# Regrouping the attention sums of a pre-norm transformer layer: the first head group alone, the other three by halves of the queries, and the first half's FFN at other places of the loop

## The chip, the cores and the metric

One Trainium2 chip, all eight of its cores, one program on each. A core takes half the tokens of one of the four batch entries as queries (512 of 1024) and writes the 512 x 128 rows of the result that belong to them; nothing is exchanged between cores. The metric is the device time in microseconds of the slowest core. The engines of a core are named as in the profile: PE (TensorE matmuls) with PEld (its weight loads), DVE (VectorE), ACT (ScalarE), POOL (GpSimd), SP (SyncE, which issues most DMAs).

## The reference

```
x = inputs                                   # (4, 1024, 128)
n = layernorm(x)
q = n * rotation, k = n * entangle, v = n    # 16 heads of 8 channels
x = x + softmax(q k^T / sqrt(8)) v
w(W) = W's ternary rounding per row, times the row's mean magnitude
h = layernorm(x) @ w(w_fc).T + gate * (layernorm(x) @ v.T @ fast_b.T @ u.T)
x = x + relu(h)^2 @ w(w_proj).T              # 128 -> 512 -> 128
```

## The kernel before, in words

**Heads, groups, blocks.** The 16 heads are four groups of four; PE computes the four heads of a group in the four 32-row strips of its array for the scores and in the four 32-column strips for the outputs. Scores lie transposed: keys on partitions (8 key tiles, `TILES`), the 512 queries along the free axis. Group 0 is done tile by tile ahead of the others. The rest of the work is cut in `OUTPUTS`, pairs of a group and of the query tiles taken: group 1 with all queries, then groups 2 and 3 with the first half of the queries (`PASSES[0]`), then both with the second half. `BLOCKS` (L110) lists 24 blocks of equal work, b = 0 to 23: eight of group 1 (one key tile, 512 queries) and four for each of the others (two key tiles, 256 queries). A block is four PSUM banks of scores.

**The loop (L755 to L767).** In iteration b, PE waits until the first of the two exps of block b is done, writes the scores of block b+1 (`score`, L616), does what `other_work(b)` (L710) has for this b, and multiplies the exps of block b-1 with the values into the output bank (`pv`, L630). ACT runs only exps there (L495), two for each block, 1024 columns each. `first_values` (L652) adds the products that were left over from the first group, by `BEHIND_TILE` and `BEHIND_BLOCK`; with group 1's first three blocks these are done in pieces of 256 queries (`PIECES`).

**Results.** PSUM bank 7 (`o_bank`) holds the sums. `RESULTS` (L68) says which outputs share the bank until VectorE reads it: groups 0 and 1 (result 0), groups 2 and 3 of the first half (result 1), of the second half (result 2). A head's 8 channels and its sum of weights take 9 of its 32 rows, at `VALUES_AT`. `evacuate(r)` (L1016) waits for the last product of result r and copies the bank to SBUF; PE transposes the copy (`transpose_output`, in the iterations `OUT_AT`); `add_attention(r)` (L1022) takes reciprocals, multiplies (one instruction per piece of channels), and adds the result to `centred` and to X. In `pv`, L640 and L641, the first product of an output that opens a result waits until the result before it has been copied: `pe.wait_ge(s_ev, FIRST_OUTPUTS.index(G))`.

**Other work in the loop.** At the iterations named in L148 to L159: four steps of a low-rank product (`LOW_RANK_AT`), two sets of weight transposes (`W_AT`), the transposes of the first query half for the FFN (`FFN_T_AT`) and its four hidden chunks (`FFN_H_AT`). All share PSUM bank 6, which `take_aux` (L523) hands on: each user waits for the reader of the one before.

**VectorE's order** is written out in L1098 to L1122 and is a plain sequence: row magnitudes and masks of the weights, the four copies of `low_rank_factors`, `evacuate(0)`, `add_attention(0)`, `centre_weights`, `copy_weights(0)`, `copy_weights(1)`, `evacuate(1)`, `add_attention(1)`, the first half's FFN, `evacuate(2)`, `add_attention(2)`, the second half's FFN. Each waits for its own semaphore, so each also waits for what stands ahead of it.

**Behind the loop (L768 to L794)** PE ends the products of block 23, projects the first half's FFN (`project(0, ...)`, four matmuls for each of two query tiles) around the transposes of result 2, transposes the second half's rows, and runs its four hidden matmuls and eight projections; ACT copies the transposed rows and clips the hidden ones at zero, DVE multiplies, ACT scales the first half's projections, POOL adds their rows and DVE the second half's, and three DMAs store the result.

Of the kernel before, what the change touches and what calls it, by code (L numbers as in the profile page):

```python
# [18 lines left out]
D = C // H  # L19
P = 128  # L20
OWN = B * T // CORES
TILES = T // P
# [3 lines left out]
QN = 2  # L26
QT_TILES = OT // QN
QW = OWN // QN
HG = 4
GROUPS = H // HG  # L30

HEADS = [(0, 7, 8, 15), (1, 2, 9, 10), (3, 4, 5, 6), (11, 12, 13, 14)]
# [14 lines left out]
VALUES = D + 1  # L47
MOVES_OF_FIRST = 16 * 2 * 3

ROUNDED_FROM = 5  # L50
VALUES_AT = [VALUES * (g % 2) for g in range(GROUPS)]
HID, RANK = 512, 16
HC = HID // P
EPS = 1e-5
# [6 lines left out]
ALL = range(OT)  # L61
PASSES = [range(QT_TILES * f, QT_TILES * (f + 1)) for f in range(QN)]

OUTPUTS = [(0, ALL), (1, ALL), (2, PASSES[0]), (3, PASSES[0]), (2, PASSES[1]), (3, PASSES[1])]
PER_RESULT = 2


RESULTS = [([OUTPUTS[G][0] for G in (first, first + 1)], OUTPUTS[first][1], first + 1) for first in range(0, len(OUTPUTS), PER_RESULT)]  # L68
FIRST_OUTPUTS = [last + 1 - PER_RESULT for _, _, last in RESULTS]


LATE_AT, LATE = D * HEADS[2][0], D * HG


def width_of(G):
# [52 lines left out]
FIRST_EXPS = [sum(len(first_runs(j)) for j in range(jt)) for jt in range(TILES + 1)]  # L128
# [5 lines left out]
def exps_of_blocks(b):  # L134

    return FIRST_EXPS[TILES] + (0 if b == 0 else len(first_runs(TILES)) + 2 * (b - 1))
# [8 lines left out]
UNSHIFTED = len(first_runs(0))  # L145


OUT_AT = [10, 17]  # L148
LOW_RANK_AT = [4, 6, 8, 9]


PIECES_OF_BLOCKS = 3
PIECES = [(0, 0, None)] + [(0, jt, half) for jt in range(1, TILES) for half in range(QN)]
PIECES += [(1, b, half) for b in range(PIECES_OF_BLOCKS) for half in range(QN)]
BEHIND_TILE = [0, 1, 1, 2, 1, 2, 2]
BEHIND_BLOCK = [2, 2, 2, 3, 3]
W_AT = [13, 15]
FFN_T_AT = 18
FFN_H_AT = [19, 20, 21, 22]  # L159
WARM_UP = [12, 2, 1, 2]  # L160


def build(nc, x_in, rot, ent, fast_b, w_fc, w_proj, u_in, v_in, gate, out):
    with ExitStack() as ctx:
# [21 lines left out]
        late_p = [b[:, 0:P] for b in (aux_ps, o_bank)]  # L186
# [106 lines left out]
        s_E = sem("s_exps")  # L293
# [16 lines left out]
        s_relu2 = sem("s_ffn_relu2")  # L310
        s_tail_relu = sem("s_tail_relu")
        s_fp = sem("s_ffn_projected")
        s_finv = sem("s_ffn_variance_inverse")
        s_scaled = sem("s_ffn_projected_scaled")
# [199 lines left out]
        def _(pe):  # L514
# [8 lines left out]
            def take_aux(reader):  # L523
                pe.wait_ge(*turn[0])
                turn[0] = reader
# [23 lines left out]
            for t in range(TILES):  # L549
                last = nc.tensor.matmul(sums_ps[:, H * t:H * (t + 1)], squares[:, P * t:P * (t + 1)], head_w[:, :],  # L550
                                        start=True, stop=True)
# [78 lines left out]
            def pv(G, jt, half=None):  # L630

                width, (g, tiles) = width_of(G), OUTPUTS[G]
                columns = slice(P * tiles[0], P * tiles[0] + width)
                of_unit = slice(0, width) if half is None else slice(QW * half, QW * (half + 1))
                if half is not None:
                    columns = of_unit
                if jt == 0 and half != 1 and G < GROUPS:
                    pe.wait_ge(s_v[g], 1)
                start, stop = jt == 0 and G in FIRST_OUTPUTS, jt == TILES - 1 and G in [last for _, _, last in RESULTS]
                if jt == 0 and G in FIRST_OUTPUTS[1:]:  # L640
                    pe.wait_ge(s_ev, FIRST_OUTPUTS.index(G))  # L641
                for h in range(HG):
                    at, i = PLACES[G, jt, h]
                    last = nc.tensor.matmul(o_bank[VW * h:VW * (h + 1), columns], V[:, jt, HG * g + h, :],  # L644
                                            E[:, at, width * i + of_unit.start:width * i + of_unit.stop],
                                            start=start, stop=stop, tile_position=(0, VW * h))
                if half != 0:
                    last.then_inc(s_pv, 1)

            pieces = iter(PIECES)  # L650

            def first_values(count):  # L652
                for _ in range(count):
                    G, jt, half = next(pieces)
                    pe.wait_ge(s_E, FIRST_EXPS[jt + 1] if G == 0 else exps_of_blocks(jt + 1))
                    pv(G, jt, half)

            def transpose_output(r, ps):
                for t in range(len(RESULTS[r][1])):
# [38 lines left out]
            def project(f, t, c, ps):  # L698
                return nc.tensor.matmul(ps, relu2[:, f, c, P * t:P * (t + 1)], W2[:, c, :], start=c == 0, stop=c == HC - 1)  # L699

            def hidden_chunk(c):

                if c % 2 == 0:
                    take_aux((s_relu, 1 + c // 2))
                pe.wait_ge(s_fTc, 1)
                last = hidden(0, c, aux_ps[:, QW * (c % 2):QW * (c % 2 + 1)])
                if c % 2 == 1:
                    last.then_inc(s_fc, 1)

            def other_work(n):  # L710
                if n in LOW_RANK_AT:
                    low_rank_step(LOW_RANK_AT.index(n))
                if n in OUT_AT:
                    r = OUT_AT.index(n)
                    pe.wait_ge(s_ev, r + 1)
                    take_aux((s_att, r + 1))
                    transpose_output(r, aux_ps)
                if n in W_AT:
                    transpose_weights(W_AT.index(n))
                if n == FFN_T_AT:  # L720
                    take_aux((s_fTc, 1))
                    ffn_transpose(0, ffn_ps)
                if n in FFN_H_AT:
                    hidden_chunk(FFN_H_AT.index(n))

            pe.wait_ge(s_flag, 1)
            general = pe.value_load(flag[0:1, 0:1], min_val=0, max_val=1)
# [27 lines left out]
            for b in range(len(BLOCKS)):  # L755

                pe.wait_ge(s_E, exps_of_blocks(b) + 1)
                if b < LAST_BLOCK:
                    score(b + 1)
                if b + 1 < len(BEHIND_BLOCK):  # L760
                    first_values(BEHIND_BLOCK[b + 1])
                other_work(b)
                if b > PIECES_OF_BLOCKS:
                    G, tiles = BLOCKS[b - 1]
                    pe.wait_ge(s_E, exps_of_blocks(b))
                    for jt in tiles:
                        pv(G, jt)  # L767
            G, tiles = BLOCKS[LAST_BLOCK]  # L768
# [1 line left out]
                pe.wait_ge(s_E, exps_of_blocks(LAST_BLOCK) + 2 * (i + 1))  # L770
                pv(G, jt)

            pe.wait_ge(s_relu2, 2)
            take_aux((s_scaled, QT_TILES))
            project(0, 0, 0, late_p[0])
            project(0, 0, 1, late_p[0])
            pe.wait_ge(s_ev, len(RESULTS))
            transpose_output(len(RESULTS) - 1, tail_att)
            project(0, 0, 2, late_p[0])
            project(0, 0, 3, late_p[0])  # L780
            project(0, 1, 0, late_p[1])
            project(0, 1, 1, late_p[1])
            ffn_transpose(1, tail_t)
            project(0, 1, 2, late_p[1])
            project(0, 1, 3, late_p[1]).then_inc(s_fp, 1)
            pe.wait_ge(s_fTc, 2)
            for c in range(HC):
                hidden(1, c, tail_h[c]).then_inc(s_fc, 1)
# [26 lines left out]
        def _(dve):  # L815
# [230 lines left out]
            def low_rank_factors():  # L1046
                dve.wait_ge(s_lt, 1)
                nc.vector.tensor_copy(uT[:, :], aux_ps[0:RANK, :]).then_inc(s_lr, 1)  # L1048
                dve.wait_ge(s_lw, 32)
                dve.wait_ge(s_lt, 2)  # L1050
                nc.vector.tensor_scalar(fbv[:, :], aux_ps[0:RANK, 0:C], gate_c[:, 0:1], None, ALU.mult).then_inc(s_lr, 1)
                for i, part in enumerate(LOW_RANK_PARTS):
                    dve.wait_ge(s_lt, 3 + i)
                    nc.vector.tensor_copy(low_rank[:, part, :].rearrange("p t c -> p (t c)"),  # L1054
                                          aux_ps[:, C * part.start:C * part.stop]).then_inc(s_lr, 1)

            def centre_weights():
                dve.wait_ge(s_tern, 1)
                dve.wait_ge(s_lr, 2 + len(LOW_RANK_PARTS))
                wc = Chain(dve, c_centre)  # L1060

                wc.link(nc.vector.tensor_tensor(out=wfc[:, :, :], in0=wfc[:, :, :], in1=low_rank[:, :, :], op=ALU.add))
                wc.link(nc.vector.tensor_reduce(wsum[:, :], wfc[:, :, :], AX_X, ALU.add))
                nc.vector.scalar_tensor_tensor(out=wfc[:, :, :], in0=wsum[:, :].rearrange("p (t o) -> p t o", o=1).to_broadcast([P, HC, C]),
                                               scalar=-1.0 / C, in1=wfc[:, :, :], op0=ALU.mult, op1=ALU.add).then_inc(s_w1, 1)
# [31 lines left out]

            row_magnitudes()  # L1098
            weight_masks()
            low_rank_factors()  # L1100
            evacuate(0)
            add_attention(0)
            centre_weights()
            copy_weights(0)
            copy_weights(1)
# [46 lines left out]
```

## Time and profile before

| | |
|---|---|
| median of 3 runs | 88.34 us (88.2 to 88.78) |
| the profiled execution's own time | 88.31 us |
| span of its slowest core (core 1) | 86.6 us; 1.7 us of the time lie outside the span |
| spans of the eight cores | 84.7 to 86.6 us |
| busy, core 1 | PE 73.5 (85%), ACT 69.3 (80%), DVE 39.5 (46%), PEld 34.5 (40%), POOL 19.7 (23%) |

An execution of 88.31 us was profiled, and the page shows its slowest core. Stretches in which engines wait show as gaps in their rows; a row's bracket gives the idle time ahead of it and what ended it. Each fp32 matmul appears as two records (x8 for four matmuls), one of the rounded fp32r type as one.

### The profile page before, as it was taken

To read this page: it belongs to the slowest core of one execution; us is meant where nothing else is said; L and a number is where in the kernel's file an instruction comes from. 1 tells how busy PE (TensorE), PEld (TensorE's weight loads), DVE (VectorE), ACT (ScalarE), POOL (GpSimd) and SP (SyncE) were. 2 spreads that over 40 slices of the span, in tenths; PEclk is the share of its full clock that TensorE was granted. 3 is DMA by queue.
4 is the path that set the end of the run, shared out by engine and by line. 5 is a ranking of instruction groups with operands and counts; after the bars stand their busy time and mean duration, and the time that the engine had idled before them with its cause. 6 is when DMAs were issued, how large, how long until landed. Compare 5 with 4: busy or idle time off the path is not lost.

```text
span 86.6 us, 1942 instructions; the slowest of 8 cores (84.7 to 86.6 us)
## 1 busy us (share of the span) xinstructions
PE 73.5 (85%) x794; PEld 34.5 (40%) x794; DVE 39.5 (46%) x116; ACT 69.3 (80%) x84; POOL 19.7 (23%) x40
## 2 busy tenths in 40 slices
PE   2979766899787968999986899899999999999970
PEld 1324411223233324432243453455544554567960
DVE  4798999999800000030113159430346251628550
ACT  2978409999999999999999484999999999901630
POOL 5585030192999970000000000000000000000030
PEclk9999999999999999999999858999999999999999
DMA  0738100169979797810000000000000000000004
GB/s 0 243 46 153 71 0 11 26 95 146 138 152 137 214 140 100 152 24 0 8 0 0 0 0 0 8 0 0 0 8 0 0 0 0 8 0 0 0 0 121
DMA packets 4123, 4.33 MB, mean 50 GB/s; under 512 B 1536, under 2 KB 3088, under 8 KB 4112
## 3 DMA queue, kind: packets, MB, share of 16 engines
q1 hardware_dynamic: 3680, 3.85, 24.9%
q10 hardware_dynamic: 432, 0.33, 1.1%
q8 instruction: 8, 0.13, 0.6%
q14 instruction: 3, 0.02, 0.1%
HBM read 1.09 MB, written 0.26 MB: 16 GB/s over the span
## 4 chain that ended last, share of the span: by engine, by line
ACT 36%; PE 32%; DVE 11%; DMA 7%; SPq 4%; POOL 3%; issue 2%; DVEq 0%
ACT E L495 36%; PE psum L644 13%; PE psum L625 6%; PE psum L696 5%; SPq L383 4%; DMA QT<-QS 4%; DMA X<-in_x 3%; POOL rstd L429 3%; PE psum L699 3%; PE psum L660 2%; DVE K L915 1%; DVE KS L940 1%; PE psum L674 1%; PE psum L692 1%; DVE bn L824 1%
## 5 line engine op out<-in xcount | busy, mean ns | idle before, releaser
L495 ACT ACTIVATE E<-psum 128x1024 f32<-128x1024 f32 (+2 forms) x66 | 57.9, 1013 | 3.1 <-PE psum L625 2.7
L644 PE MATMUL psum<-E,V 128*32 128x256 f32 (+1 forms) x464 | 34.7, 416 | 1.2 <-DVE o_sb L1020 1.2
L644 PEld LDWEIGHTS psum<-E,V 128*32 128x32 f32 x464 | 12.3, 110 | 14.5 <-issue 5.1
L625 PE MATMUL psum<-QT,KT 32*128 32x256 f32 (+1 forms) x160 | 12.4, 366 | 2.9 <-ACT E L495 1.7
L625 PEld LDWEIGHTS psum<-QT,KT 32*128 32x128 f32 x160 | 6.5, 185 | 16.1 <-ACT E L495 14.9
L465 POOL TENSOR_TENSOR y<-projected,X 128x256 f32<-128x256 f32 x1 | 0.7, 729 | 51.0 <-ACT projected L507 51.0
L518 PE MATMUL psum<-warm 128*128 128x512 bf16 x17 | 6.0, 494 | 1.5 <-DVE warm L817 1.5
L1048 DVE COPY uT<-psum 16x512 f32<-16x512 f32 x1 | 0.7, 679 | 14.4 <-PE psum L668 14.4
L559 PE MATMUL psum<-Q_with_shift,K 32*128 32x512 f32 x32 | 4.6, 640 | 1.3 <-ACT E L495 1.2
L696 PE MATMUL psum<-fT,W 128*128 128x256 f32 x16 | 4.8, 412 | 0.0
L495 ACT ACTIVATE E<-psum,shift_all 128x512 f32<-128x512 f32 (+1 forms) x2 | 2.1, 1110 | 3.2 <-PE psum L732 3.2
L699 PE MATMUL psum<-W,relu 128*128 128x128 f32 x32 | 4.3, 278 | 0.0
L699 PEld LDWEIGHTS psum<-W,relu 128*128 128x128 f32 x32 | 4.0, 191 | 0.5 <-issue 0.4
L443 POOL COPY V<-XN 128x128 f32<-128x128 f32 (+1 forms) x6 | 2.0, 378 | 8.5 <-DVE QS L949 4.7
L1086 DVE TENSOR_SCALAR relu<-psum 128x512 f32<-128x512 f32 x2 | 1.4, 692 | 5.4 <-PE psum L696 5.4
L1081 DVE COPY W<-psum 128x512 f32<-128x512 f32 x2 | 1.4, 692 | 5.0 <-PE psum L685 5.0
L518 PEld LDWEIGHTS psum<-warm 128*128 128x128 bf16 x17 | 2.0, 125 | 4.0 <-issue 2.2
L499 ACT COPY fT<-psum 128x256 f32<-128x256 f32 x1 | 0.4, 372 | 3.8 <-PE psum L692 3.8
L460 POOL TENSOR_TENSOR w_above<-w_above,w_below 128x512 f32<-128x512 f32 x2 | 2.9, 1464 | 1.7 <-DVE w_below L1012 1.7
L429 POOL TENSOR_TENSOR rstd<-var,neg_half 128x2 f32<-128x2 f32 x4 | 2.7, 700 | 1.4 <-DVE var L836 1.4
L1054 DVE COPY low_rank<-psum 128x256 f32<-128x256 f32 x2 | 0.8, 425 | 4.8 <-PE psum L674 4.8
L696 PEld LDWEIGHTS psum<-fT,W 128*128 128x128 f32 x16 | 2.6, 189 | 0.9 <-ACT fT L499 0.2
(115 smaller groups left out, 79.8 us busy)
## 6 DMA issues: line engine op xcount, KB each, us to landing
KT<-KS SPq DMA_DIRECT2D x6, 256.0 KB, 4.7
QT<-QS SPq DMA_DIRECT2D x7, 128.0 KB, 4.4
X<-in_x SPq DMA_DIRECT2D x2, 128.0 KB, 3.0
X<-in_x ACTq DMA_DIRECT2D x2, 128.0 KB, 3.2
w_fc<-in_L_ffn_w_fc SPq DMA_DIRECT2D x1, 256.0 KB, 4.4
w_proj<-in_L_ffn_w_proj SPq DMA_DIRECT2D x1, 256.0 KB, 5.2
QT<-QS SPq DMA_DIRECT2D x2, 64.0 KB
out<-y SPq DMA_DIRECT2D x1, 128.0 KB, 1.8
```

The costliest lines, as they stand in the source:

```text
L383: sp.dma_start(rows[QUAD_ROWS * i:QUAD_ROWS * (i + n), :].bitcast(F32), places[c:c + n * D, :, :].bitcast(F32)).then_inc(s_moved[0], 16)
L429: nc.gpsimd.tensor_tensor(out=rstd[:, tiles], in0=var[:, tiles], in1=neg_half[:, 0:STEP], op=ALU.pow).then_inc(s_rstd, 1)
L443: last = nc.gpsimd.tensor_copy(V[:, :, HG * g:HG * (g + 1), :][:, :, slots, at:at + D], channels)
L460: nc.gpsimd.tensor_tensor(out=o, in0=x, in1=z, op=op).then_inc(s_step, 1)
L495: nc.scalar.activation(E[:, at:at + banks, columns], scores[:, :, columns], ACT.Exp, bias=shift_all[:, 0:1] if n < UNSHIFTED else 0.0).the ...
L518: nc.tensor.matmul(ps, warm[:, 0:P], warm[:, :], start=True, stop=True)
L559: last = nc.tensor.matmul(bank(at), K0[rows, P * jt:P * (jt + 1)], queries[rows, :], start=True, stop=True, tile_position=(QUAD_ROWS * h, 0))
L625: last = nc.tensor.matmul(bank(block_banks(b)[h])[:, width * i:width * (i + 1)], KT[rows, g - 1, P * jt:P * (jt + 1)], QT[rows, g, P * q[0 ...
L644: last = nc.tensor.matmul(o_bank[VW * h:VW * (h + 1), columns], V[:, jt, HG * g + h, :], E[:, at, width * i + of_unit.start:width * i + of ...
L660: last = nc.tensor.transpose(ps[:, P * t:P * (t + 1)], o_sb[r % 2][:, P * t:P * (t + 1)], ident[:, :])
L696: return nc.tensor.matmul(ps, W1[:, P * c:P * (c + 1)], fT[:, f, :], start=True, stop=True)
L699: return nc.tensor.matmul(ps, relu2[:, f, c, P * t:P * (t + 1)], W2[:, c, :], start=c == 0, stop=c == HC - 1)
```

## The change

Group 0 has a result of its own (all queries). Groups 1, 2 and 3 share a result, once for the first half of the queries and once for the second, so that `OUTPUTS` has seven entries and `BLOCKS` again 24: b = 0 to 11 are groups 1, 2, 3 of the first half, b = 12 to 23 those of the second. `VALUES_AT` gives each of the three its own rows. `OUT_AT`, `LOW_RANK_AT`, `W_AT`, `FFN_T_AT` and `FFN_H_AT` name other iterations. Two further iterations (`FFN_P_AT`) project the first query tile, which goes from the part behind the loop. In VectorE's order `low_rank_factors` goes behind `add_attention(0)`. The pieces of group 1 go.

```diff
-VALUES_AT = [VALUES * (g % 2) for g in range(GROUPS)]
+VALUES_AT = [0] + [VALUES * g for g in range(GROUPS - 1)]
-OUTPUTS = [(0, ALL), (1, ALL), (2, PASSES[0]), (3, PASSES[0]), (2, PASSES[1]), (3, PASSES[1])]
-PER_RESULT = 2
-RESULTS = [([OUTPUTS[G][0] for G in (first, first + 1)], OUTPUTS[first][1], first + 1) for first in range(0, len(OUTPUTS), PER_RESULT)]
-FIRST_OUTPUTS = [last + 1 - PER_RESULT for _, _, last in RESULTS]
-LATE_AT, LATE = D * HEADS[2][0], D * HG
+OUTPUTS = [(0, ALL)] + [(g, tiles) for tiles in PASSES for g in range(1, GROUPS)]
+RESULTS = [([0], ALL, 0)] + [(list(range(1, GROUPS)), tiles, (GROUPS - 1) * (f + 1)) for f, tiles in enumerate(PASSES)]
+FIRST_OUTPUTS = [0] + [last + 1 for _, _, last in RESULTS[:-1]]
+LATE_AT, LATE = D * HEADS[1][0], P // 2 - 2 * D
...
-OUT_AT = [10, 17]
-LOW_RANK_AT = [4, 6, 8, 9]
-PIECES_OF_BLOCKS = 3
-PIECES = [(0, 0, None)] + [(0, jt, half) for jt in range(1, TILES) for half in range(QN)]
-PIECES += [(1, b, half) for b in range(PIECES_OF_BLOCKS) for half in range(QN)]
-BEHIND_TILE = [0, 1, 1, 2, 1, 2, 2]
-BEHIND_BLOCK = [2, 2, 2, 3, 3]
-W_AT = [13, 15]
-FFN_T_AT = 18
-FFN_H_AT = [19, 20, 21, 22]
+OUT_AT = [2, 14]
+LOW_RANK_AT = [4, 5, 7, 8]
+PIECES = [(0, None)] + [(jt, half) for jt in range(1, TILES) for half in range(QN)]
+BEHIND_TILE = [0, 1, 1, 2, 2, 3, 2]
+BEHIND_BLOCK = [2, 2]
+W_AT = [11, 13]
+FFN_T_AT = 16
+FFN_H_AT = [17, 18, 19, 20]
+FFN_P_AT = [21, 22]
...
-                start, stop = jt == 0 and G in FIRST_OUTPUTS, jt == TILES - 1 and G in [last for _, _, last in RESULTS]
+                start, stop = jt == 0 and G in FIRST_OUTPUTS, jt == TILES - 1 and half != 0 and G in [last for _, _, last in RESULTS]
...
-                    G, jt, half = next(pieces)
-                    pe.wait_ge(s_E, FIRST_EXPS[jt + 1] if G == 0 else exps_of_blocks(jt + 1))
-                    pv(G, jt, half)
+                    jt, half = next(pieces)
+                    pe.wait_ge(s_E, FIRST_EXPS[jt + 1])
+                    pv(0, jt, half)
...
+                if n in FFN_P_AT:
+                    i = FFN_P_AT.index(n)
+                    if i == 0:
+                        pe.wait_ge(s_relu2, 2)
+                        take_aux((s_scaled, 1))
+                    for c in range(HC)[HC // 2 * i:HC // 2 * (i + 1)]:
+                        project(0, 0, c, late_p[0])
...
-                if b > PIECES_OF_BLOCKS:
+                if b > 0:
...
-            pe.wait_ge(s_relu2, 2)
-            take_aux((s_scaled, QT_TILES))
-            project(0, 0, 0, late_p[0])
-            project(0, 0, 1, late_p[0])
             pe.wait_ge(s_ev, len(RESULTS))
             transpose_output(len(RESULTS) - 1, tail_att)
-            project(0, 0, 2, late_p[0])
-            project(0, 0, 3, late_p[0])
-            project(0, 1, 0, late_p[1])
-            project(0, 1, 1, late_p[1])
+            for c in range(HC):
+                last = project(0, 1, c, late_p[1])
+            last.then_inc(s_fp, 1)
             ffn_transpose(1, tail_t)
-            project(0, 1, 2, late_p[1])
-            project(0, 1, 3, late_p[1]).then_inc(s_fp, 1)
...
             weight_masks()
-            low_rank_factors()
             evacuate(0)
             add_attention(0)
+            low_rank_factors()
             centre_weights()
             copy_weights(0)
             copy_weights(1)
```

## Rows read from the trace of the kernel before

**Rows 1.** Spans and granted TensorE clock by core.

```profile
core 1: 86.6 us, clock 0.980
core 2: 85.9 us, clock 1.000
```

**Rows 2.** The chain of waits of core 1: start, us, what.

```profile
22.69 21.27 ACT E L495 x24
...
63.37 0.51 PE psum L625 x8
...
74.38 2.73 PE psum L644 x48
```

**Rows 3.** Timeline of core 3 at the loop's stall: start, us, engine, instruction, [idle before].

```profile
45.50 0.51 PE L625 MATMUL psum<-QT,KT 32*128 32x256 f32 x8
...
46.48 0.42 DVE L1054 COPY low_rank<-psum 128x256 f32<-128x256 f32 x1 [1.45 <-PE psum L674]
46.83 0.68 DVE L1020 COPY o_sb<-psum 128x512 f32<-128x512 f32 x1
...
47.65 1.07 PE L644 MATMUL psum<-E,V 128*32 128x256 f32 x16 [1.21 <-DVE o_sb L1020]
...
49.21 7.63 ACT L495 ACTIVATE E<-psum 128x1024 f32<-128x1024 f32 x8 [1.05 <-PE psum L625]
```

**Rows 4.** Timeline of core 3, iteration 13: the first weight transposes.

```profile
54.59 0.66 PE L685 MATMUL psum<-ident,w_fc 128*128 128x128 f32 x4
...
55.17 1.07 PE L644 MATMUL psum<-E,V 128*32 128x256 f32 x16
55.28 0.69 DVE L1081 COPY W<-psum 128x512 f32<-128x512 f32 x1 [1.11 <-PE psum L685]
```

**Rows 5.** Timeline of core 1, iterations 20 to 22.

```profile
69.54 0.70 PE L696 MATMUL psum<-fT,W 128*128 128x256 f32 x2
70.17 1.07 PE L644 MATMUL psum<-E,V 128*32 128x256 f32 x16
...
71.01 0.69 DVE L1088 TENSOR_TENSOR relu<-relu 128x512 f32<-128x512 f32 x1
...
71.17 0.51 PE L625 MATMUL psum<-QT,KT 32*128 32x256 f32 x8
...
73.24 0.51 PE L625 MATMUL psum<-QT,KT 32*128 32x256 f32 x8
```

**Rows 6.** Timeline of core 1, the end: from the last copy of the sums on.

```profile
77.18 0.42 DVE L1020 COPY o_sb<-psum 128x256 f32<-128x256 f32 x1 [1.34 <-PE psum L644]
...
77.66 0.44 PE L660 MATMUL psum<-ident,o_sb 128*128 128x128 f32 x2
...
77.93 1.06 PE L699 MATMUL psum<-W,relu 128*128 128x128 f32 x8
...
78.43 0.36 DVE L1036 TENSOR_TENSOR att<-psum,rden 128x64 f32<-128x64 f32 x2
78.82 0.29 DVE L1044 TENSOR_TENSOR centred<-centred,att 128x128 f32<-128x128 f32 x1
```

**Rows 7.** Timeline of core 3: result 0's multiplications.

```profile
50.18 0.62 DVE L1036 TENSOR_TENSOR att<-psum,rden 128x64 f32<-128x64 f32 x4
```

**Rows 8.** Timeline of core 1: scores, products and a DMA issue in the first blocks.

```profile
28.10 1.31 SPq L377 DMA_DIRECT2D QT<-QS  x1
...
29.34 1.07 PE L644 MATMUL psum<-E,V 128*32 128x256 f32 x16
...
31.16 0.51 PE L625 MATMUL psum<-QT,KT 32*128 32x512 f32 x4 [0.75 <-ACT E L495]
...
41.09 1.07 PE L644 MATMUL psum<-E,V 128*32 128x512 f32 x8
```

**Rows 9.** Core 1 in stretches: us, PE busy, granted clock.

```profile
47.00:48.00 1.00, 0.00 (x0) 1.00 0.00 0
...
51.00:52.00 1.00, 1.00 (x16) 0.50 0.00 0
```

## The prediction

> **What bounds the kernel now.** Four views were read in this order. The spans by core [rows 1] come first: the slowest core is core 1, the only one whose mean clock was visibly below full, 86.6 us against 85.9 for the next, so about 0.7 us of the time comes from a drop that one core had. The chain of waits [rows 2] is to show who bounds which stretch: ACT's exps in one piece of 21.27 us from 22.69 on, then, from 63.37 to the end of the products at 74.38 + 2.73 = 77.11, PE without a break. So the loop is ACT's at first and PE's at its end, and behind the loop stands a serial tail of 7 us. The timeline around the only interruption that all cores have [rows 3] is shown on core 3, whose clock stayed full. VectorE copies the output bank (0.68 us) only behind a low-rank copy (0.42 us); PE sits idle for 1.21 us until it may write that bank again, and ACT for 1.05 us for want of scores. Last, the timeline of the burdened iterations [rows 5]: from one score to the next score it is 71.17 to 73.24, 2.07 us, with a hidden chunk in it (scores 0.44, chunk 70.17 - 69.54 = 0.63, products 1.00). Without extra work PE needs 0.44 + 1.00 = 1.44. ACT wants 7.63 / 8 = 0.95 us for an exp [rows 3], about 1.9 for a block and somewhat less where exps overlap. A block with a hidden chunk is therefore PE's, one without is ACT's.
>
> **Cutting group 1 by query halves.** Its eight blocks now issue eight score matmuls of 256 columns where there were four of 512, and 16 records of products for 8. The scores take 0.51 us either way [rows 5, 8], the products 1.07 either way [rows 8]. Exps, their sizes and their number stay. Cost 0; the bounds are 0 and, if the extra weight loads showed, a few hundredths per block, all beside ACT.
>
> **The wait for result 0, and where it goes.** Group 0's last piece is now issued in iteration 0. On core 1 that is the stretch at 29.34 [rows 8]: products end at 30.41, VectorE is idle there (masks done, low-rank copies now behind), and its 0.68 us copy [rows 3] ends near 31.2. The first product of block 0 stands in iteration 1, behind a score at 31.16, so near 31.60. The wait has 0.4 us of cover and should vanish. Result 0's four transposes go to iteration 2, which becomes 0.44 + 0.58 + 1.00 = 2.02 us once; the lead of the scores takes that. So the 1.05 us of iteration 9 goes.
>
> **But the same wait returns in iteration 13.** Result 1 now ends with block 11, whose products are issued in iteration 12, and block 12 opens result 2 in iteration 13: its first product waits for `evacuate(1)`. In VectorE's order `evacuate(1)` stands behind `copy_weights(1)`, and that waits for the second weight transposes, which `W_AT` puts in iteration 13, on PE just ahead of the waiting product. Before, the transposes were at 15 and result 1 opened at 17, so the order did no harm. What is queued behind the waiting product on PE is the score of block 15, for which ACT waits. The price, from the score: 0.44, the four transposes end 0.66 after that [rows 4], VectorE starts 0.03 later, 0.69 for the weights [rows 4], 0.42 for half a bank [rows 6] with 0.07 of overlap as in [rows 3], 0.14 to the product: 2.31 us to the first product, against 47.65 - 45.50 = 2.15 in iteration 9 before. The stall is 0.16 longer: 1.05 out, 1.21 in. Bounds: 1.0, if all handovers overlap better, and 1.4.
>
> **Up to iteration 17.** The low-rank steps, W transposes and result 1's two transposes (0.37 instead of result 0's 0.58) are spread over iterations that hold nothing else, and fewer of them stand between the stall and the burdened end. The before lost some hundredths per exp there (0.95 us each behind the stall). I take -0.2, bounds 0 and -0.35.
>
> **The burdened end.** Before: the score of iteration 17 at 63.37 [rows 2], of iteration 22 at 73.24 [rows 5], which is 9.87 us, then 0.44 + 0.63 + 2.80 to 77.11: 13.74. After, iterations 17 to 20 hold hidden chunks, 4 x 2.07 = 8.28. Iteration 21 holds half a projection of tile 0: two fp32 matmuls of 128 x 128, 0.45 to 0.7 us, taken as 0.53 from the tail, where four of them took 1.06 us as eight records [rows 6]; the ends are guesses of what a weight load in front or overlap with the products would make of it. It also waits for `relu2`: VectorE ends that at 71.70, 2.16 us behind the chunk's start at 69.54 [rows 5], while PE would be there 2.07 us behind it; with 0.06 for the signal the wait is 0.15 (0 to 0.3). So iteration 21 is 0.44 + 0.15 + 0.53 + 1.00 = 2.12, and 22 is 0.44 + 0.53 before the final 2.80. Sum 14.17: +0.43, all on the path, because this stretch is PE's. Bounds +0.2 and +0.7. With ACT's lead of 0.4 us used up after two such iterations, ACT waits too, but PE's chain already counts it.
>
> **The tail.** What leaves it is the projection of tile 0, half of it ahead of result 2's transposes. But those follow VectorE's copy (77.18 + 0.42, transposes at 77.66 [rows 6]), and the rest lay beside VectorE's additions: saved, 0 to 0.05. What comes: result 2 has three groups. The reciprocal has 24 columns for 16 (0.05), there are four multiplications for two (0.62 for four [rows 7] against 0.36 [rows 6], two of them narrower: 0.2 to 0.26), and the addition to `centred` has 192 columns for 128 (0 to 0.15 on 0.29 [rows 6], taken as 0.07). All are in series ahead of the last transposes: +0.33, bounds 0.2 and 0.45.
>
> **DMAs.** Groups 2 and 3 are needed by the scores of blocks 4 and 8, not 8 and 12. Group 2's last query transfer is issued at 28.10 [rows 8] and block 4's score comes two blocks of 1.9 behind the 31.16 of block 2's, near 34.9, nearly 7 us later; the queue is otherwise as before. Cost 0; each tenth by which it were late would be a tenth of PE's and, beyond the lead of 0.4, of ACT's.
>
> **Sum.** 0.16 - 0.2 + 0.43 + 0.33 = +0.72 us on the profiled execution's own 88.31 us (span 86.6 and 1.7 outside), 89.0. That execution is within 0.1% of the median 88.34, so the sum is used as it is. It assumes that the slowest core again has one drop of the clock, as core 1 had behind the old stall; the new stall is as long, and iteration 12 ahead of it has an idle 0.4 us.
>
> **The clock.** Core 1's PE was idle throughout the 47th microsecond, and three to four microseconds later its granted clock was 0.50, the 1.2 GHz level [rows 9]; core 3 had the same wait and kept 2.4 GHz. The Trainium skill, "TensorE: Matmul & The Clock Gate", section "What's actually happening", says that the half-rate clock is the default and sustained activity releases it. By that rule the emptier tail speaks against the change; the trace agrees on one core of two, and the sum above does not use it.
>
> **The rivals.**
> 1. *The stall really goes* (15%). For it: iteration 1 has the cover. Against it: VectorE's written order. It would hold if the copy of result 1 did not stand behind the weights' copy in effect. Then -1.21 in the sum, and without the stall no core drops, 85.9 for 86.6 [rows 1]: 88.31 + 0.72 - 1.21 - 0.7 = 87.1.
> 2. *The same stall, hidden from ACT* (7%): ACT's lead covers PE's idle 1.3 us. Against it, 1.21 of PE cost 1.05 of ACT before [rows 3]. 89.0 - 1.1 = 87.9.
> 3. *Forecast's sum, but no core drops its clock* (13%): 89.0 - 0.7 = 88.3. The drop hit one core of eight.
> 4. *The clock falls in the tail* (15%). PE's idle times there grow: 0.5 us for the copy, now unfilled, about 0.5 more ahead of the last transposes, 0.4 for the copy of the transposed rows. If a core then runs part of the last 4 us of hidden and projection matmuls at half rate, it loses about what core 1 lost to its drop, 0.7 against core 2 to 1.9 against the shortest core's 84.7, taken as 1.5, and up to twice that. It decides once PE's idle share there exceeds that around the old stall. If it hits a core that has had its drop: 89.0 + 1.5 = 90.5.
>
> **How the numbers follow.** The forecast, stall moved and end burdened, has 50%, 89.0 with a range of its own from 88.5 to 89.7 (the bounds of the terms). A measurement tells about 1% from no change, 87.45 to 89.2 us. Faster is rival 1, 15%. Same is rivals 2 and 3 (20%) and two thirds of the forecast (33%): 53%. Slower is the rest of the forecast and rival 4: 32%. The range 87.2 to 90.2 leaves out about half of rival 1 and half of rival 4.
>
> **What would show it.** Right: in the changed kernel VectorE's copy of o_sb for result 1 starts right behind the second copy of W, PE's products wait for it about 1.3 us near 55 us, ACT stands about 1.2 us there and nowhere near 48; four scores in a row 2.07 us apart; four multiplications behind the last reciprocal. Wrong: no wait of PE for o_sb anywhere; ACT's exps unbroken; or a core with half the clock behind 76 us.

## The result and the profile after

The changed kernel takes 88.69 us in the median of 20 runs (88.02 to 89.22), the kernel before 88.87 us in the median of 20 (87.21 to 89.78). The ratio of the two is 1.0095 with a 95% interval of 1.0052 to 1.0137, or 0.8 us slower. The ratio leaves out executions that took over 1.5% more than the fastest of the same kernel, all of them here of the kernel before, which is why the plain medians have the other sign. By either figure the two kernels lie within 1% of each other, so the argument below goes by stages of undisturbed cores. The profiled execution of the changed kernel took 88.39 us.

Spans and granted clock of the eight cores come first; those shown are the slowest and the one used below.

```profile
core 0: 86.6 us, clock 1.000
...
core 3: 85.8 us, clock 1.000
```

No core lost its clock in this execution in a way that shows in the mean (core 1 before had 0.980 [rows 1]). So the slowest cores don't compare, but core 3 does: it kept full clock both times (mean granted clock 1.000), and its span went from 84.7 to 85.8 us. The timeline of ACT on core 3 of the changed kernel, from the first exp on, shows where it waits:

```profile
12.70 2.12 ACT L493 ACTIVATE E<-psum,shift_all 128x512 f32<-128x512 f32 x2 [3.23 <-PE psum L737]
14.70 41.02 ACT L493 ACTIVATE E<-psum 128x512 f32<-128x512 f32 x46
56.89 15.51 ACT L493 ACTIVATE E<-psum 128x1024 f32<-128x1024 f32 x16 [1.16 <-PE psum L623]
72.68 2.07 ACT L493 ACTIVATE E<-psum 128x512 f32<-128x512 f32 x4 [0.28 <-PE psum L623]
78.84 0.37 ACT L497 COPY fT<-psum 128x256 f32<-128x256 f32 x1 [4.09 <-PE psum L690]
```

The exps run on past 49.21, where they stopped for 1.05 us before [rows 3], and stop for 1.16 us at 56.89 instead. A second, shorter stop, 0.28 us, is new and stands ahead of the last block's exps. The timeline of core 3 with all engines shows four stretches: the new place of result 0's copy, the new stop, the end of the loop, and the tail.

```profile
30.34 0.69 DVE L1018 COPY o_sb<-psum 128x512 f32<-128x512 f32 x1 [6.97 <-PE psum L642]
...
31.46 1.07 PE L642 MATMUL psum<-E,V 128*32 128x256 f32 x16
...
53.02 0.51 PE L623 MATMUL psum<-QT,KT 32*128 32x256 f32 x8
53.46 0.66 PE L683 MATMUL psum<-ident,w_proj 128*128 128x128 f32 x4
54.16 0.69 DVE L1079 COPY W<-psum 128x512 f32<-128x512 f32 x1 [2.97 <-PE psum L683]
54.76 0.41 DVE L1018 COPY o_sb<-psum 128x256 f32<-128x256 f32 x1
55.32 1.07 PE L642 MATMUL psum<-E,V 128*32 128x256 f32 x16 [1.21 <-DVE o_sb L1018]
56.32 0.51 PE L623 MATMUL psum<-QT,KT 32*128 32x256 f32 x8
...
61.63 0.51 PE L623 MATMUL psum<-QT,KT 32*128 32x256 f32 x8
...
63.70 0.51 PE L623 MATMUL psum<-QT,KT 32*128 32x256 f32 x8
...
69.73 0.69 DVE L1086 TENSOR_TENSOR relu<-relu 128x512 f32<-128x512 f32 x1
69.90 0.51 PE L623 MATMUL psum<-QT,KT 32*128 32x256 f32 x8
70.48 0.71 PE L697 MATMUL psum<-W,relu 128*128 128x128 f32 x4
71.12 1.07 PE L642 MATMUL psum<-E,V 128*32 128x256 f32 x16
72.12 0.51 PE L623 MATMUL psum<-QT,KT 32*128 32x256 f32 x8
...
76.06 0.42 DVE L1018 COPY o_sb<-psum 128x256 f32<-128x256 f32 x1 [5.64 <-PE psum L642]
...
77.02 0.31 DVE L1028 RECIPROCAL rden<-psum 128x24 f32<-128x24 f32 x1 [0.53 <-PE psum L658]
77.36 0.55 DVE L1034 TENSOR_TENSOR att<-psum,rden 128x32 f32<-128x32 f32 x4
```

Result 0's copy (30.34) ends at 31.03, when the next score starts, and nobody waits for it: the products behind that score (31.46) have no bracket. At 54.16 the copy of W and right behind it the copy of result 1 stand between PE and its products at 55.32; from score to score it is 56.32 - 53.02 = 3.30 us, against 3.15 around the old stop (45.50 [rows 3] to 48.65, below). From 61.63 to the end of the products no row of PE has a bracket: 2.07 us to the next score, and with half a projection 72.12 - 69.90 = 2.22.

The rows of core 3 in the kernel before that belong to these:

```profile
12.52 2.12 ACT L495 ACTIVATE E<-psum,shift_all 128x512 f32<-128x512 f32 x2 [3.23 <-PE psum L732]
...
48.65 0.51 PE L625 MATMUL psum<-QT,KT 32*128 32x256 f32 x8
...
61.48 0.51 PE L625 MATMUL psum<-QT,KT 32*128 32x256 f32 x8
...
71.35 0.51 PE L625 MATMUL psum<-QT,KT 32*128 32x256 f32 x8
...
75.15 0.71 PE L699 MATMUL psum<-W,relu 128*128 128x128 f32 x4
75.29 0.42 DVE L1020 COPY o_sb<-psum 128x256 f32<-128x256 f32 x1 [1.34 <-PE psum L644]
...
77.74 0.37 ACT L499 COPY fT<-psum 128x256 f32<-128x256 f32 x1 [3.77 <-PE psum L692]
```

On core 3, measured from the first exp (12.52 before, 12.70 after), the time runs apart like this:

| core 3, us | before | after | difference |
|---|---|---|---|
| first exp to the score of iteration 17 (61.48; 61.63) | 48.96 | 48.93 | -0.03 |
| from there to the score of iteration 22 (71.35; 72.12) | 9.87 | 10.49 | +0.62 |
| to VectorE's last copy of o_sb (75.29; 76.06) | 3.94 | 3.94 | 0 |
| to ACT's copy of the transposed rows (77.74; 78.84) | 2.45 | 2.78 | +0.33 |
| sum | 65.22 | 66.14 | +0.92 |

Behind that the two tails are alike. For the whole of this stretch the other cores that neither lost their clock nor had an ACT stop before 24 us needed 65.24 to 65.33 us before (cores 2, 5, 6, 7) and 66.09 to 66.18 after (cores 1, 2, 5, 7), so core 3 stands for them.

### The profile page after: what moved, and what is told of

Same layout as the page of the kernel before. It is cut to its first block, busy times and chain, and to the rows that moved or that the text cites. A ratio compares the mean times of both kernels' runs of the same rounds, so it can differ in the third digit from the quotient of the medians.

```text
span 86.6 us, 2089 instructions; the slowest of 8 cores (85.5 to 86.6 us)
## 1 busy us (share of the span) xinstructions
PE 72.4 (84%) x866; PEld 36.3 (42%) x866; DVE 40.1 (46%) x118; ACT 69.4 (80%) x84; POOL 19.9 (23%) x40
## 4 chain that ended last, share of the span: by engine, by line
ACT 39%; PE 26%; DVE 14%; DMA 7%; SPq 5%; POOL 3%; issue 3%; DVEq 0%
ACT E L493 38%; PE psum L642 10%; PE psum L694 5%; SPq L381 5%; PE psum L623 4%; DMA QT<-QS 4%; DMA X<-in_x 3%; PE psum L697 3%; POOL rstd L427 3%; DVE K L913 1%; DVE KS L938 1%; PE psum L690 1%; DVE o_sb L1018 1%; DVE relu L1086 1%; DVE relu L1084 1%
## 5 line engine op out<-in xcount | busy, mean ns | idle before, releaser
L642 PE MATMUL psum<-E,V 128*32 128x256 f32 (+1 forms) x504 | 33.8, 388 | 1.2 <-DVE o_sb L1018 1.2
L642 PEld LDWEIGHTS psum<-E,V 128*32 128x32 f32 x504 | 13.4, 109 | 14.2 <-ACT E L493 4.3
L623 PE MATMUL psum<-QT,KT 32*128 32x256 f32 x192 | 12.2, 328 | 2.8 <-ACT E L493 2.1
L623 PEld LDWEIGHTS psum<-QT,KT 32*128 32x128 f32 x192 | 7.3, 183 | 13.3 <-ACT E L493 11.7
L1018 DVE COPY o_sb<-psum 128x256 f32<-128x256 f32 (+1 forms) x3 | 1.5, 511 | 13.2 <-PE psum L642 13.2
L1028 DVE RECIPROCAL rden<-psum 128x24 f32<-128x24 f32 (+1 forms) x3 | 0.9, 292 | 5.5 <-PE psum L658 5.5
```

What stands on the lines that cost most here:

```text
L623: last = nc.tensor.matmul(bank(block_banks(b)[h])[:, width * i:width * (i + 1)], KT[rows, g - 1, P * jt:P * (jt + 1)], QT[rows, g, P * q[0 ...
L1018: nc.vector.tensor_copy(o_sb[r % 2][:, 0:width], o_bank[:, P * tiles[0]:P * tiles[0] + width]).then_inc(s_ev, 1)
```

## The experiments

Theory: three terms make the difference, the stop that moved, the burdened end of the loop, and VectorE's longer tail; each can be taken away by itself. Comparisons below are stage by stage on core 3, whose mean clock was 0.996 or more in all of these profiles; the ratios are to the kernel before.

**1. The copy of result 1 ahead of W's.**

```diff
             copy_weights(0)
-            copy_weights(1)
             evacuate(1)
+            copy_weights(1)
```

> The changed kernel with one line of VectorE's order moved: the copy of result 1 ahead of the second copy of W. Theory (the wait of iteration 13 is VectorE's written order): PE's 1.21 us wait for o_sb and ACT's 1.16 us are gone, block 15's score follows block 14's after 2.0 us instead of 3.30, and the time falls by 1.2 us, to about 0.986 of the changed kernel (87.5 against 88.7). Rival (the wait is the handover of the output bank itself, half a bank's copy behind the last product): PE still waits some 0.5 us in iteration 13 and the time falls by 0.7 us (the 0.69 us of the W copy) at most.

Measured: ratio 0.9895 [0.9841, 0.9949], 87.83 us. Timeline of core 3, iterations 12 and 13:

```profile
53.19 0.42 DVE L1018 COPY o_sb<-psum 128x256 f32<-128x256 f32 x1 [1.77 <-PE psum L642]
53.26 0.51 PE L623 MATMUL psum<-QT,KT 32*128 32x256 f32 x8
...
54.28 1.07 PE L642 MATMUL psum<-E,V 128*32 128x256 f32 x16
54.39 0.69 DVE L1079 COPY W<-psum 128x512 f32<-128x512 f32 x1 [0.78 <-PE psum L683]
55.28 0.51 PE L623 MATMUL psum<-QT,KT 32*128 32x256 f32 x8
```

The bank is copied while PE computes scores and transposes, the products at 54.28 follow without a wait, and from score to score it is 2.02 us. From first exp to ACT's copy of the transposed rows core 3 takes 64.92 us (12.88 to 77.80), 1.22 under the changed kernel. The rival's half a microsecond isn't there. With the transposes where they were, the order was the whole wait. Seen through the two ratios the gain is nearer 2%, but their intervals allow the 1.4% of the trace.

**2. The projection put back behind the loop.**

```diff
-                if n in FFN_P_AT:
...
+            pe.wait_ge(s_relu2, 2)
+            take_aux((s_scaled, QT_TILES))
+            project(0, 0, 0, late_p[0])
+            project(0, 0, 1, late_p[0])
             pe.wait_ge(s_ev, len(RESULTS))
             transpose_output(len(RESULTS) - 1, tail_att)
+            project(0, 0, 2, late_p[0])
...
```

> The changed kernel with the projection of the first query tile put back behind the loop, in the order of the kernel before. Theory (the end of the loop is PE's, and each half of the projection lengthens it, while behind the loop it lies beside VectorE): the scores of iterations 17 and 22 are 9.9 us apart instead of 10.49, the last products end 0.8 us sooner, the tail is as long, so the time falls by 0.6 to 0.9 us. The stall at iteration 13 stays at 1.16 us of ACT. Rival (the end is ACT's, the projection in the loop is hidden): the products end within 0.2 us of where they did and the tail grows by up to 0.6 us: no change or slower.

Measured: ratio 0.9915 [0.9872, 0.9958], 87.64 us. Timeline of core 3: ACT's stop, the last iterations and the start of the tail.

```profile
56.63 17.48 ACT L493 ACTIVATE E<-psum 128x1024 f32<-128x1024 f32 x20 [1.16 <-PE psum L623]
...
69.65 0.51 PE L623 MATMUL psum<-QT,KT 32*128 32x256 f32 x8
...
71.28 0.51 PE L623 MATMUL psum<-QT,KT 32*128 32x256 f32 x8
...
74.87 0.42 DVE L1018 COPY o_sb<-psum 128x256 f32<-128x256 f32 x1 [4.70 <-PE psum L642]
...
77.64 0.37 ACT L497 COPY fT<-psum 128x256 f32<-128x256 f32 x1 [3.53 <-PE psum L690]
```

The last two scores are 1.63 us apart, not 2.22, and the scores of iterations 17 and 22 9.91 us, not 10.49. From the last score to the copy of o_sb it is 3.59 instead of 3.94, and from that copy to ACT's copy 2.77, as in the changed kernel: the projection costs nothing where it is put back, since VectorE is what PE waits for there. From the first exp (12.35) to ACT's copy 65.29, which is 0.85 under the changed kernel. ACT's 1.16 us stop is still there, the one of 0.28 is gone. The rival falls. The ratio shows more than the trace: core 3 needs 0.07 us more than in the kernel before, not 0.9% less. The difference lies outside this stretch of core 3; drops of the clock in the kernel before, counted under "The clock" below, are a likely part of it.

**3. Both.**

> Both edits: the copy of result 1 ahead of the second copy of W, and the first tile's projection behind the loop. Theory: the two terms add, 2.0 us under the changed kernel, and what is left against the kernel before is its 1.05 us stall gone and 0.33 us of VectorE's longer tail: about 1.2 us faster than the kernel before (0.986). Rival (each of the two only uncovers the other's wait): no more than the larger of the two alone, 1.2 us under the changed kernel, about 0.995 of the kernel before.

Measured: ratio 0.9799 [0.9712, 0.9886], 86.64 us, spans of 83.4 to 84.4. Timeline of ACT on core 3:

```profile
12.67 2.12 ACT L493 ACTIVATE E<-psum,shift_all 128x512 f32<-128x512 f32 x2 [3.23 <-PE psum L730]
14.68 58.46 ACT L493 ACTIVATE E<-psum 128x512 f32<-128x512 f32 x66
76.66 0.37 ACT L497 COPY fT<-psum 128x256 f32<-128x256 f32 x1 [3.52 <-PE psum L690]
```

The 66 exps stand in one row without a wait that shows. From the first exp to ACT's copy it takes 63.99, 2.15 under the changed kernel, and 1.22 + 0.85 is 2.07: the two terms add. This version is faster than both kernels. Against the kernel before it is 1.23 us shorter in this stretch, though its tail is still the longer one.

**4. The kernel before with a low-rank step sooner.**

```diff
-LOW_RANK_AT = [4, 6, 8, 9]
+LOW_RANK_AT = [4, 6, 7, 8]
```

> The kernel before with its last low-rank step one iteration sooner for two of the steps (4, 6, 7, 8 in place of 4, 6, 8, 9), nothing else. Theory (its stall, too, is the order of VectorE: the last low-rank copy ahead of the bank's copy): PE's wait for o_sb in iteration 9 falls from 1.21 to about 0.4 us, ACT's from 1.05 to 0.2, and the time by 0.8 to 1.0 us: so the stall was to be had without regrouping. Rival (the 0.68 us copy of the whole bank is the wait): PE still waits about 0.8 us and the time falls by at most 0.4 us.

Measured: ratio 0.9829 [0.9751, 0.9907], 86.87 us. Timeline of core 3:

```profile
45.81 0.69 DVE L1020 COPY o_sb<-psum 128x512 f32<-128x512 f32 x1 [0.60 <-PE psum L644]
...
46.65 1.07 PE L644 MATMUL psum<-E,V 128*32 128x256 f32 x16 [0.47 <-DVE o_sb L1020]
```

VectorE, whose last low-rank copy ended at 45.20, stands idle for 0.60 us ahead of the bank's copy instead of being late for it, PE waits 0.47 us, and ACT's exps show no stop: from the first exp (12.54) to ACT's copy (76.73) 64.19 us, 1.03 under the kernel before. So the end of ACT's old stall could be had with two numbers and no regrouping; between this version and that of experiment 3 the intervals don't decide.

**5. The tail without two multiplications.** In the version of experiment 3, `add_attention` passes over group 1 in the last result; the attention of group 1 is missing from the second half of the queries.

```diff
                 for i, g in enumerate(groups):
+                    if r == len(RESULTS) - 1 and g == 1:
+                        continue
```

> The kernel with both edits, with group 1 left out of the multiplications of the last result (second half of the queries, so that its attention is missing there): two of four multiplications go. Theory (the longer tail is VectorE's additional instructions in series): from VectorE's last copy of o_sb to ACT's copy of the transposed rows it takes 2.55 us instead of 2.77 (2.46 in the kernel before; the wider reciprocal and addition stay), and the time falls by 0.2 us. Rival (the longer tail is PE's, whose projections now lie otherwise around the transposes): 2.77 stays.

Measured: 86.39 us, ratio 0.9809 [0.945, 1.0169], too wide to tell 0.2 us. The timeline of core 3 tells it:

```profile
74.10 0.42 DVE L1018 COPY o_sb<-psum 128x256 f32<-128x256 f32 x1 [4.69 <-PE psum L642]
...
75.40 0.35 DVE L1036 TENSOR_TENSOR att<-psum,rden 128x64 f32<-128x64 f32 x2
75.79 0.36 DVE L1044 TENSOR_TENSOR centred<-centred,att 128x192 f32<-128x192 f32 x1
...
76.68 0.37 ACT L497 COPY fT<-psum 128x256 f32<-128x256 f32 x1 [3.34 <-PE psum L690]
```

From copy to copy 2.58 us (2.76 in experiment 3, 2.45 in the kernel before): the two multiplications are 0.18 of the 0.31, and the wider reciprocal (0.31 for 0.26) and addition (0.36 for 0.29) account for 0.12, nearly all of the rest.

**6. W's second transposes one iteration sooner**, VectorE's order as in the changed kernel.

```diff
-W_AT = [11, 13]
+W_AT = [11, 12]
```

> The changed kernel with W's second transposes in iteration 12 instead of 13, VectorE's order as it is. Theory (it is the meeting of the transposes with the first product of the new result, through VectorE's order): the wait of iteration 13 goes as in the first experiment, the scores of blocks 14 and 15 are 1.6 to 2.1 us apart instead of 3.30, and the time falls by 1.0 to 1.2 us under the changed kernel. Rival (the order alone costs it, wherever the transposes stand, because the W copy still runs between the last product and the bank's copy): PE still waits 0.5 us or more in iteration 13 and the gain is at most 0.7 us.

Measured: ratio 0.9986 [0.9933, 1.0039], 87.81 us. Timeline of core 3:

```profile
52.45 0.69 DVE L1079 COPY W<-psum 128x512 f32<-128x512 f32 x1 [1.33 <-PE psum L683]
53.35 0.51 PE L623 MATMUL psum<-QT,KT 32*128 32x256 f32 x8
53.48 0.42 DVE L1018 COPY o_sb<-psum 128x256 f32<-128x256 f32 x1 [0.34 <-PE psum L642]
54.06 1.07 PE L642 MATMUL psum<-E,V 128*32 128x256 f32 x16 [0.20 <-DVE o_sb L1018]
55.06 0.51 PE L623 MATMUL psum<-QT,KT 32*128 32x256 f32 x8
```

W's copy now lies beside the last products of result 1, the bank's copy waits for these (0.34) and not for W, PE's wait is 0.20 us, and from score to score it is 1.71. From the first exp (12.55) to ACT's copy core 3 needs 65.14, 1.00 under the changed kernel. The rival's 0.5 us isn't reached: it took both, the order and the iteration.

## Why the prediction came out as it did

- **Direction and size.** By the ratio 0.8 us slower was measured, +0.72 was the sum, and +0.92 is what core 3 lost. One term was too small. The absolute time is another matter ("The clock" below).
- **Cutting group 1 by halves costs next to nothing**: on core 3 the score of iteration 9 comes 33.07 us behind the first exp (45.77 - 12.70), 32.98 before, 0.09 more. Other work lies in these iterations too, and no experiment takes this term by itself.
- **The wait for result 0 goes**: the row at 30.34 shows it. It ends at 31.03 and the products that need the bank start at 31.46, so the cover is the 0.4 us of the working.
- **The same wait returns in iteration 13**: right, and experiments 1 and 6 show both halves of the reason. From the score to the first product it is 55.32 - 53.02 = 2.30 us where the working gives 2.31; PE's idle time in it is 1.21, ACT's stop 1.16 for 1.21.
- **Up to iteration 17**: 0.16 - 0.2 = -0.04 was forecast, -0.03 measured. In pieces it is +0.09 up to iteration 9, +0.15 for the stop from score to score (3.30 for 3.15), and -0.27 for the seven other iterations up to 17 (12.56 for 12.83), so the -0.2 was somewhat short and the +0.09 made up for it. That the small waits spread over these iterations make up the -0.27 is only argued.
- **The burdened end is the step that missed.** Its mechanism was right (experiment 2), its size was 0.62 us, not 0.43. The term that was mis-sized is half a projection: taken as 0.53 us from the tail, where four such matmuls run behind each other, it measured 0.64 between a score and the products (71.12 - 70.48). The trace of the kernel before had a closer row: two such matmuls by themselves at 75.15, in a row of 0.71 us, as long as a hidden chunk's 0.70, which costs 0.63 from start to start [rows 5]. That two matmuls by themselves pay for their first weight load, which a run of four pays once, is argued and not shown. Both halves together make 0.2 us. The wait for `relu2` was as forecast: 70.48 - 69.90 is 0.58 where 0.44 would be without it. ACT's 0.28 us stop ahead of the last block belongs to these iterations: it is gone in experiments 2 and 3.
- **The tail**: +0.33 forecast and measured, and experiment 5 divides it nearly as the working did.
- **The clock, and what was luck.** The 89.0 us assumed that the slowest core again loses its clock in the loop, as core 1 did. In the profiled execution after none did, and in 18 of its 20 executions no core's mean clock was under 0.99. So the condition of rival 3 held, which gives 88.3 us, and 88.69 lies between that and 89.0. What made up for the missing drop is in part the 0.2 us of the burdened end; in the profiled execution it is also that the slowest core, 0, was late for another reason (below). The difference between the kernels on core 3 doesn't rest on the assumption, but that the absolute time came within 0.3 us of the forecast is partly luck. Nor did a core fall in the emptier tail (rival 4): from 76 to 83 us the stretches of all eight cores show a granted clock of 1.00, though core 3's PE was busy for only 1.77 of the 3 us from 76 to 79. Core 3 also kept 2.4 GHz behind the 1.21 us wait at 54. The Trainium skill ("TensorE: Matmul & The Clock Gate", "What's actually happening") makes half rate the state that an idle engine falls back to; no run here shows it at these two places.
- **What the drop costs, and how often it comes.** The 0.7 us are what core 1's drop added to the slowest span. The core itself lost 1.6 us: from the first exp to ACT's copy it needed 66.81 us before (12.83 to 79.64), core 3 65.22. In 36 of the 40 executions of the kernel before that accompany the experiments, at least one core had a mean clock of 0.981 or less, in the changed kernel in 2 of 20, in experiment 2, which has the same stop, in 1 of 12, and in experiment 4, which is the kernel before with most of its stop gone, in 1 of 6. So in the executions on record most drops went with the old stop, which the prediction had only as rival 3. It isn't the length of the stop alone, since the new one is as long; and experiments 1 and 3, which have no such stop, still show a drop in 6 of 12 and 3 of 6 executions, at places that no trace shows. What decides stays open.

## What to carry to other kernels

A wait that is removed by reordering is gone only if the new order is followed on every engine that hands the buffer over: write down for the first writer of a bank who copies it, what stands ahead of that copy in its engine's program, and what that in turn waits for. Here one line of VectorE's order was worth 1.2 us, more than the whole change moved. A change of 1% is read from the stages of a core that kept its clock: here the ratios and medians also hold how often a core lost it. Work goes into a loop for free only where the loop is bound by another engine; at the end of this one PE was the bound, and the same matmuls lay beside VectorE's tail for nothing.

## What was not expected of the hardware

Core 0 was the slowest core after, and on it ACT stopped once more, at the first scores with rounded operands (`score_rounded`); the timeline of ACT on that core:

```profile
23.40 33.17 ACT L493 ACTIVATE E<-psum 128x512 f32<-128x512 f32 x37 [0.77 <-PE psum L564]
```

The scores at L564 are the first that need moved operands, and the DMAs that move them are the same in both kernels. Before, cores 0 and 4 waited there for 0.27 and 0.58 us; in the changed kernel cores 0 and 6 for 0.77 each and core 4 for 0.18. So it isn't always the same core that is late there. It isn't the only way to be late either: cores 1, 2 and 5 of the changed kernel had no such stop and spans of 86.3 to 86.4, with their first exp at 13.21 to 13.33, 0.5 to 0.6 us behind core 3's.

A lower clock can also cost time ahead of the loop. In experiment 6 core 5 has a mean clock of 0.980. The row of PE just before the drop, and a stretch of its PE (window, length, busy, clock, DMA share, GB/s) show where; from 9 to 11 us the granted clock was 0.50, the 1.2 GHz level.

```profile
7.08 2.48 PE L538 MATMUL psum<-ident,XN 128*128 128x128 f32 x8 [1.17 <-ACT XN L480]
...
8.00:12.00 4.00, 3.94 (x23) 0.57 0.20 60
```

Its first exp came at 14.09 us, on core 3 of the same execution at 12.55. More than half of that lateness isn't the clock's: VectorE's first statistics, which wait for the input, started at 4.38, on core 3 at 3.52. Core 2 is the fairer comparison. Its input came as late (4.42), its PE was idle even longer (1.50 us against 1.17), it kept full clock, and its first exp came at 13.46. So the drop cost 0.6 to 0.7 us, less than half of what core 1 lost in the loop before. In experiment 4 core 6 lost its clock at the same place, behind 1.20 us of idle PE. Why it strikes one core and not the next is open; no run was made for it.
